# A mixture-of-experts layer in f32: the dense result's copy goes to ACT, and the last gathered chunk is summed one dense block sooner

**Profiler page.** How to read it: one execution, slowest core, us unless ns; L and a number is a source line. 1 busy time by engine, 2 the same in 40 slices (tenths; PEclk the granted TensorE clock), 3 DMA queues, 4 the chain that set the end, 5 groups by cost and what they waited for, 6 DMA issues and landing times.

```text
span 713.7 us, 13660 instructions
## 1 busy us (share of the span) xinstructions
PE 632.3 (89%) x3792; PEld 517.9 (73%) x3793; DVE 484.7 (68%) x1223; ACT 344.2 (48%) x673; POOL 463.2 (65%) x471
## 2 busy tenths in 40 slices
PE   2897877887967889999999998999999999999991
PEld 1565655665533469999999998999999976666650
DVE  5458885998742557676776777747366567969674
ACT  7498517763541125455555553555555535422521
POOL 6100007777776757777777777777777777777771
PEclk9999998999988999999999999999999999999996
DMA  8998994111111326777777786888888783311221
GB/s 255 415 424 226 366 397 172 48 49 52 49 52 40 108 85 196 228 225 223 224 227 221 221 222 185 224 238 218 227 227 229 201 245 106 97 51 52 72 60 46
DMA packets 141798, 128.49 MB, mean 180 GB/s; under 512 B 11542, under 2 KB 127086, under 8 KB 141294
## 3 DMA queue, kind: packets, MB, share of 16 engines
q1 hardware_dynamic: 127430, 98.73, 44.6%
q0 software_dynamic: 14336, 29.39, 13.5%
HBM read 56.77 MB, written 71.30 MB: 179 GB/s over the span
## 4 chain that ended last, share of the span: by engine, by line
PE 75%; DVE 15%; ACT 5%; issue 3%; DMA 1%; POOL 1%; DVEq 0%; ACTq 0%; SPq 0%
PE GU L839 17%; PE OT L859 13%; PE XT L828 6%; PE HT L848 6%; PE GU L896 5%; PE GU L897 5%; PE XT L905 5%; PE GU L774 2%; PE OT L646 2%; PE GU L775 2%; DVE arena L1252 2%; PE GU L629 2%; PE GU L630 2%; PE MI L790 1%; ACT arena L940 1%
## 5 line engine op out<-in xcount | busy, mean ns | idle before, releaser
L544 POOL DMA_INDIRECT xs_dram<-x1r,slots x224 | 227.9, 1018 | 162.6 <-DVE slots L1354 85.8
L552 POOL DMA_INDIRECT arena<-os_dram,slots x224 | 220.9, 986 | 68.3 <-issue 56.1
L839 PE MATMUL GU<-wgu_sb,arena 128*128 x832 | 142.7, 315 | 0.2
L839 PEld LDWEIGHTS GU<-wgu_sb,arena 128*128 128x128 f32 x832 | 124.9, 191 | 1.7 <-issue 1.3
L1481 DVE TENSOR_TENSOR mlpw_sb<-GU,mlpw_sb 128x352 f32<-128x352 f32 x104 | 54.5, 524 | 100.7 <-ACT mlpw_sb L1093 90.5
L859 PE MATMUL OT<-wd_sb,arena 88*128 x832 | 112.4, 278 | 0.9 <-ACT ol L1103 0.9
L1103 ACT ACTIVATE ol<-OT 128x512 f32<-128x512 f32 x104 | 62.1, 597 | 98.5 <-PE OT L859 96.7
L859 PEld LDWEIGHTS OT<-wd_sb,arena 88*128 88x128 f32 x832 | 102.3, 194 | 2.4 <-issue 1.9
L1093 ACT ACTIVATE mlpw_sb<-GU 128x352 f32<-128x352 f32 x104 | 48.3, 464 | 57.0 <-PE GU L839 56.5
L1530 DVE SCALAR_TENSOR_TENSOR x_all<-arena,wk,x_all 128x128 f32<-128x128 f32 x224 | 63.4, 344 | 11.5 <-DMA arena<-os_dram,slots 11.5
L1490 DVE COPY arena<-HT 88x512 f32<-88x512 f32 x104 | 70.4, 677 | 0.0
(11 more groups left out here) (182 smaller groups left out, 897.9 us busy)
## 6 DMA issues: line engine op xcount, KB each, us to landing
arena<-xs_dram SPq DMA_DIRECT2D x104, 256.0 KB
os_dram<-ol SPq DMA_DIRECT2D x104, 256.0 KB
xs_dram<-ol SPq DMA_DIRECT2D x8, 2048.0 KB, 24.6
xs_dram<-ol SPq DMA_DIRECT2D x4, 2560.0 KB, 17.7
wgu_sb<-wgu_dram SPq DMA_DIRECT2D x1, 5632.0 KB
xs_dram<-x1r,slots POOLq DMA_INDIRECT x224, 2.2
arena<-os_dram,slots POOLq DMA_INDIRECT x224, 3.0
wd_sb<-wd_dram SPq DMA_DIRECT2D x1, 2816.0 KB
```

The lines of the kernel that those rows point to most:

```text
L544: g.indirect_dma_start(out=xs[b], out_offset=bass.IndirectOffsetOnAxis(ap=slots[:, c:c + 1], axis=0), in_=x1r[:, t, :], in_offset=None).th ...
L552: return g.indirect_dma_start(out=gbuf[:, c % 2, i, k, :], out_offset=None, in_=os[batch_of(c)], in_offset=bass.IndirectOffsetOnAxis(ap=sl ...
L839: ins = mm(GU[:, 2 * r + i // 2, (i % 2) * 2 * I:(i % 2 + 1) * 2 * I], xg[:, r, i * P:(i + 1) * P], wgu_sb[:, bass.ds(at[i], 2 * I)], star ...
```

**Old kernel.**

| | before |
|---|---|
| time, median of 3 runs | 715.98 us (714.99 to 717.34) |
| the profiled execution's own time | 715.53 us |
| its span | 713.7 us |
| mean granted clock of TensorE | 0.966 |
| PE busy | 632.3 us (89%) |
| DVE busy | 484.7 us (68%) |
| ACT busy | 344.2 us (48%) |
| POOL busy | 463.2 us (65%) |

**Reference program.**

```python
x = L0_attn_x                                        # (4, 1024, 128) f32
x = _layernorm(x + _L0_attn_ref(x, ...), axis=-1)
...
rw = _route(x, gate_w, gate_bias)                    # 8 of 64 experts for each token
expert_out = jax.vmap(lambda gw_, uw_, dw_: _mlp(x, gw_, uw_, dw_))(Wg, Wu, Wd)
routed = jnp.einsum('eth,te->th', expert_out, rw)
shared = _mlp(x, Sg, Su, Sd)
out = (routed + shared).reshape(B, S, H)
...
x = _layernorm(x + _L0_ffn_ref(x, ...), axis=-1)
```

**Change tried.** In `SUMS_IN_DENSE` round 0 of chunk 6 stands behind the product of block 35 instead of 36, so round 7 stands behind block 42 instead of 43. The copy of the dense result from `XT` to `silF`, which VectorE did behind the last round and chunk 6's statistics, is made by ACT behind the last block's SiLU and final norms and the load of the Sqrt table; it still waits for all 44 down products.

```diff
-SUMS_IN_DENSE = {8: 4, 22: 5, 36: 6}
+SUMS_IN_DENSE = {8: 4, 22: 5, 35: 6}
...
             nc.scalar.preload_act_table(ACT.Sqrt)
+            act.wait_ge(p_dd, NJ)
+            f(silF[:, 0, :], XT[:, :], ACT.Copy).then_inc(s_yF, 1)
             final_root(2)
...
-            dve.wait_ge(p_dd, NJ)
-            v.tensor_copy(silF[:, 0, :], XT[:, :]).then_inc(s_yF, 1)
             dve.wait_ge(p_yF, 1)
```

**Predicted.** GpSimd's row gathers were taken to bound the end, with round 7 at 701.62; product 43 to about 704.2, then 1.82 matmuls, 0.60 copy, 1.11 transposes and 0.15 hand-overs gave +2.0 us: 717.9 us, range 716.7 to 718.9.

**Effect.** About level: a run takes 0.29% more time than it did.

The changed kernel is slower by a little: 717.08 us, median of 42 runs (714.26 to 720.18), against 714.61 us (711.85 to 718.73, 42 runs) for the kernel before. The ratio is 1.0029, 95% interval [1.0016, 1.0043]; on 714.61 us that is +2.1 us, between +1.1 and +3.1. The means of the two series differ by 2.10 us, the medians by 2.47. The sum behind the forecast, +2.0 us, has the size right; the case that the forecast called the likeliest, no change within 0.3%, is not what the interval shows, since it excludes no change. The forecast time, 717.9 us, stood on a first median of three runs, 715.98 us, which the longer series puts 1.4 us lower.

A forecast was written before the change was run, and what follows sets the result against it.

The forecast's parts named there:

- The sum behind the forecast: Kernel's end: product 43, down matmuls, ACT's copy and transposes follow round 7, ending near 707.9 instead of 705.82, +2.0 us.
- the case that the forecast called the likeliest: Whole kernel's time: no change within 0.3%, given chance 0.51.
- The gathers set the pace, and round 7 starts where it did.: End of chunk 6: GpSimd's row gathers, not TensorE, set the pace; round 7 again starts at 701.62.
- The rival that the gathers would run earlier: Rounds done sooner bring gathers forward: one 1.26 us slot with full-clock matmuls about 715.8, two 714.6; faster had 0.05.
- mis-sized term: Last down matmuls on TensorE, behind product 43: 1.82 us at granted clock 0.58, ending near 706.0.
- Faster 0.05, within 0.3% 0.51, slower 0.44.: Whole kernel's time: chances of the three outcomes, split because the 718.1 limit lies next to the 717.9 us estimate.
- the other side that the forecast named: Round 7 lands one gather slot (1.26 us) earlier, matmuls take 0.9 instead of 1.82: about 715.8, no change.
- The removed 0.66 us copy is already in the sum.: VectorE's tail: removing its 0.66 us copy, with statistics now beside the matmuls, is already counted in the +2.0 us.

**Why the sum of about +2 us held, and why the call of no change failed.**

**The main cause.** GpSimd's gathers, not TensorE, decide when VectorE can add the last round of chunk 6 (round 7, the eighth gathered row of each token). Moving the rounds one block forward put block 43's product behind that round. VectorE works in program order, so the product waited for rows that it does not need, and the last down matmuls, the copy and the transposes followed it one by one. The way from the start of that round to the add of the dense result to the residual grew from 4.24 to 6.44 us: +2.20 us, against +2.1 us in the times (ratio 1.0029, interval [1.0016, 1.0043]). With the sums moved alone it was 6.53 us. With the last round alone put back behind the last product, all else of the change kept, it was 2.38 us.

**"The gathers set the pace, and round 7 starts where it did."** Right. GpSimd's row DMAs stand back to back from 267.2 us to the last one, with no gap above 0.32 us, in the traces of all six kernels that were run. VectorE sat idle 2.51 us for the last rows before and 2.62 us after. From the start of the last gather's issue to the end of the span it is 14.6 us before (713.7 - 699.11) and 16.9 after (715.5 - 698.61), a difference of 2.3 us. The rival that the gathers would run earlier did not come about, and with no wait between them there was none to shorten. The last issue began 0.50 us earlier in the trace after, but over one trace each of six kernels with the same gathers it lay anywhere from 695.3 to 699.1, and the 42 times of the kernel before spread over 6.9 us.

**The sum, and its mis-sized term.** The forecast took 2.6 us from the start of the last round to the end of the product (with no overlap), 1.82 for the down matmuls, 0.60 for the copy, 1.11 for the transposes and 0.15 for hand-overs: 6.28 us. Measured were 2.47, 2.08, 0.60, 1.12 and 0.17: 6.44 us. The mis-sized term is the down matmuls, 1.82 us forecast and 2.08 measured. The 1.82 us came from a stretch with a mean granted clock of 0.58, in which the clock was still falling (0.73 from 699 to 700, 0.50 from 700 to 701); at 0.50 throughout they take 2.08. The kernel with the copy alone on ACT made the same matmuls in 1.23 us, after almost the same idle time (3.95 us against 3.99): there the clock fell later, 1.00 from 695 to 696 and 0.61 from 696 to 697. So a price between the two levels holds for its own trace only. In the changed kernel with TensorE kept at 1.00 by useless matmuls they take 1.12 and the transposes 0.66 instead of 1.12, so 1.41 of the 6.44 us are the clock's, after 3.76 us without a matmul. The Trainium skill (TensorE: Matmul & The Clock Gate, What's actually happening) gives the array two speeds, 1.2 GHz when idle and 2.4 GHz when busy; the granted clocks of 0.50 and 1.00 in these traces agree.

**"Faster 0.05, within 0.3% 0.51, slower 0.44."** The step that failed is this last one, from the sum to the likeliest case. The sum said +2.0 us, 0.28% of 715.98 us, just under the limit of 0.3%, and I called it no change, though no term of the sum pointed to zero. What could have brought it to zero was the other side that the forecast named: a gather slot earlier (1.26 us) with the matmuls at the full clock (0.9 us instead of 1.82). Neither came: the gathers had no wait to lose, round 7 still waited 2.62 us for its rows, and the down matmuls ran at 0.50 and took 2.08 us. So the whole lengthening of the way, 2.20 us, reached the time, and the kernel is slower beyond the uncertainty: the interval's lower end is +1.1 us. Its ratio of 1.0029 itself lies just under the limit and that of the medians, 1.0035, just above, so the size was no argument for either side.

The predicted time, 717.9 us, was 0.8 above the measured 717.08, and in part that is luck. The kernel before has a median of 714.61 us in 42 runs and not the 715.98 us of the first three, which put the forecast 1.4 us too high; the medians grew by 2.47 us and not 1.92, which took 0.55 of it back.

**"The removed 0.66 us copy is already in the sum."** True, but it hid what that half of the change is worth alone, which I never worked out. With the copy on ACT and the sums left in place, the down matmuls end before the last rows land, ACT copies inside VectorE's wait, TensorE is done with the transposes 0.48 us into the last round, and the way shrinks to 2.38 us: 1.86 us less than before (711.22 us against 715.11; ratio 0.9974, interval [0.9941, 1.0007], so the trace shows the gain and the time alone does not prove it). Together with the earlier sums the copy stands on the thread whichever engine makes it, and ACT is worth only 0.09 us (6.44 against 6.53). The two halves do not add up: +2.29 and -1.86 would be +0.43, and both together cost +2.20. The Trainium skill (Perfetto Trace Analysis, Optimizing Scalar/DVE Operations) puts the overhead of a PSUM access lower for ScalarE than for VectorE; the copies here agree in the direction, 0.60 us against 0.66 to 0.69, but that is the smallest part of what moving it can do.

**Left open.** The kernel with only the last round put back was timed at a ratio of 0.9939, interval [0.9914, 0.9964], about 4.4 us below the kernel before (3.2 between the medians), where the way accounts for 1.86 us. The rest lies ahead of the last gather's issue: from there to the end of the span it is 12.67 us against 14.59. Among the runs with a mean granted clock of 0.964 or more the mean time is 1.8 us below that of the kernel before, as the way says; the kernel before has 12 of 35 runs at 0.962 or less, all of them long, and this one has one of 12. Whether the order of the sums causes that is not shown.

**What to carry to other kernels.**

In the queue of an engine that works in program order, put in front of a wait for a slow producer all work that does not need it, above all the work that feeds the longest tail on other engines; an order that "starts the sums sooner" only helps if their data are there. Handing a step to an idle engine pays by when it can start, not by the tenth of a microsecond between the two engines: look for the wait it can hide in. When two edits go into one change, cost each alone as well as both, since one can use up the slack that the other needs.

**What the runs showed that I had not expected.**

An f32 down product of 128x512 that stands alone takes 1.12 us at a granted clock of 1.00 and 2.08 us at 0.50, while in the steady stream of dense blocks each adds only 0.86 us to the profile's chain of waits. A price read from a pipelined row is too low for a tail.

In the changed kernel, seven useless matmuls in TensorE's idle time ahead of the last two down products, 2.74 and 3.60 us busy, bought 1.41 us on the way to the end, and held nothing up: the last down matmuls began 2.52 us after the start of the last round, as without them.
